# A graph layer's setup laid anew: whole loads, norms on ScalarE, counts by one-hot products, gathers in one row

## The diff under test

- `x` is loaded by four large DMAs and one small one into buffers of their own (on the ScalarE queue) and not by eight loads through two buffers. VectorE takes statistics and the inverse root (one Newton step behind ScalarE's Sqrt); ScalarE scales and shifts the rows and stores them.
- The sortedness check reads `dst` once, with one more word a row. The first `dst` of each chunk comes from the input and not from `rec`.
- The chunk counts come from one-hot matrices multiplied on TensorE and a triangular sum, where VectorE compared 1664 values sixteen times.
- The sixteen record gathers are issued in one row into sixteen buffers; the fields are split in four instructions of four records each.
- The experts' raw weights are read from the inputs, without a copy in DRAM. The batch norms are folded at the start of the loop; the bases are loaded, and the folded norms turned, after the first attention pass.

```diff
@@ sync
-            sp.dma_start(chk_a, dst.rearrange("(p n) -> p n", p=CHKP)).then_inc(sem("chk_in"), 16)
-            sp.wait_ge(sem("dve_const"), 2)
-            sp.dma_start(chk_b[0:CHKP - 1, :],
-                         dst[1:1 + (CHKP - 1) * CHKN].rearrange("(p n) -> p n", n=CHKN)).then_inc(sem("chk_in"), 16)
...
-            def load_nodes(i, h):
-
-                sp.dma_start(lnx[:, h, :, :], x[bass.ds(i * (2 * LT * P) + h * LT * P, LT * P), :].rearrange(
-                    "(t p) n -> p t n", p=P)).then_inc(sem(f"ln_ld{h}"), 16)
...
+            sp.wait_ge(sem("dve_const"), 1)
+            sp.dma_start(chk_a[:, 0:CHKN], dst.rearrange("(p n) -> p n", p=CHKP)).then_inc(sem("chk_in"), 16)
+            with nc.allow_non_contiguous_dma(reason="one word per chunk"):
+                sp.dma_start(chk_a[0:CHKP - 1, CHKN:CHKN + 1],
+                             dst[CHKN:EDGES].rearrange("(p n) -> p n", n=CHKN)[:, 0:1]).then_inc(sem("chk_in"), 16)
+                sp.wait_ge(sem("dve_const"), 3)
+                sp.dma_start(fdst[:, 0:CB - 1], dst[0:(CB - 1) * P * P].rearrange(
+                    "(j p e) -> p j e", p=P, e=P)[:, :, 0:1].rearrange("p j e -> p (j e)"),
+                             allow_slow_non_contiguous=True).then_inc(sem("fdst_in"), 16)
...
-            with sp.Fori(1, LG) as i:
-                for h in range(2):
-                    sp.wait_ge(sem(f"ln_st{h}"), DLEAD + 16 * i)
-                    load_nodes(i, h)
...
+            def keep_types(q):
+                sp.wait_ge(sem("fld_ready"), q + 1)
+                sp.dma_start(relS[4 * q * P:4 * (q + 1) * P, :].rearrange("(s p) e -> p s e", p=P),
+                             fields[:, 4 * q:4 * (q + 1), 2, :]).then_inc(sem(f"rels_out{q}"), 16)
...
+            keep_types(0)
+            sp.wait_ge(sem("rels_out0"), 16)
             load_types(0)
+            for q in range(1, 4):
+                keep_types(q)
...
-                sp.dma_start(halves(raw_s), rows(rawD[m, :, :], KH)).then_inc(sem("raw_in"), 16)
+                sp.dma_start(halves(raw_s), rows((fW1, fW2)[m // EXPERTS][m % EXPERTS, :, :], KH)
+                             ).then_inc(sem("raw_in"), 16)
@@ gpsimd
             pool.wait_ge(sem("rec_ready"), 1)
-            with pool.Fori(0, SB // 4) as i:
-                for u in range(4):
-                    wait_apart(pool, "col_ready", 8 * i + 2 * u + 2)
-                    pool.indirect_dma_start(out=irec[:, u, :], out_offset=None, in_=rec,
-                                            in_offset=bass.IndirectOffsetOnAxis(ap=colc[:, u:u + 1], axis=0)
-                                            ).then_inc(sem(f"irec_in{u}"), 16)
-            pool.wait_ge(sem("xn_ready"), 1)
+            pool.wait_ge(sem("cint_ready"), 1)
+            for n in range(SB):
+                pool.indirect_dma_start(out=irec[:, n, :], out_offset=None, in_=rec,
+                                        in_offset=bass.IndirectOffsetOnAxis(ap=cint[:, n:n + 1], axis=0)
+                                        ).then_inc(sem(f"irec_in{n // 4}"), 16)
+            pool.wait_ge(sem("fld_tp"), LEAD + SB // 2)
+            pool.wait_ge(sem("rels_out0"), 16)
+            pool.wait_ge(sem("rels_out1"), 16)
+            pool.wait_ge(sem("ln_st"), 16 * (LG + 1))
@@ scalar
+            for g in range(LG):
+                act.dma_start(lnx[g][:, 0:LT, :], x[nodes_at(g), :].rearrange("(t p) n -> p t n", p=P)
+                              ).then_inc(sem(f"ln_ld{g}"), 16)
...
-            for n, w in enumerate((fW1, fW2)):
-                act.dma_start(rawD[n * EXPERTS:(n + 1) * EXPERTS, :, :], w).then_inc(sem("setup_out"), 16)
...
+            for g in range(LG):
+                act.wait_ge(sem("ln_var"), g + 1)
+                ts = tiles_of(g)
+                act.activation(lnsq[:, ts[0]:ts[-1] + 1], lnv[:, ts[0]:ts[-1] + 1], ACT.Sqrt).then_inc(sem("ln_root"), 1)
+                act.wait_ge(sem("ln_fit"), g + 1)
+                for t in ts:
+                    act.activation(lnx[g][:, t - ts[0], :], lnx[g][:, t - ts[0], :], ACT.Identity, bias=lnb[:, t:t + 1],
+                                   scale=lnw_[:, t:t + 1]).then_inc(sem("ln_n"), 1)
+                act.wait_ge(sem("ln_n"), ts[-1] + 1)
+                act.dma_start(xnD[nodes_at(g), :].rearrange("(t p) n -> p t n", p=P), lnx[g][:, 0:LT, :]
+                              ).then_inc(sem("ln_st"), 16)
...
+            for n in range(SB):
+                act.wait_ge(sem("fld_tp"), LEAD + n + 1)
+                act.copy(table[:, :, n * P:(n + 1) * P], bank(n % 2, 0, 2 * P).rearrange("p (f e) -> p f e", f=2))
+                act.copy(places[:, n * P:(n + 1) * P], bank(n % 2, 2 * P, 3 * P)).then_inc(sem("table_cp"), 1)
@@ vector
+            def ln_stats(g):
+                dve.wait_ge(sem(f"ln_ld{g}"), 16 if g < LG - 1 else 32)
+                ts = ln_tiles(g)
+                for t in ts:
+                    link.put(dve.bn_stats(lnst[:, t - ts[0], :], lnx[g][:, t - ts[0], :]))
+                link.need()
+                for t in ts:
+                    link.put(dve.bn_aggr(lnmv[:, t, :], lnst[:, t - ts[0], :]))
...
-            for j in range(CB):
-                if j >= 2:
-                    dve.wait_ge(sem("spread"), j - 1)
-                dve.tensor_scalar(diag[:, j % 2, :], ident[:, :], tcol[:, j:j + 1], None, ALU.mult
-                                  ).then_inc(sem("diag_ready"), 1)
+            ln_inverse(0)
...
+            link(tt(moved, before, each(s_more[:, 0:TILES - 1], CB), ALU.mult))
+            link(dve.tensor_reduce(slot_c[:, 0:CB], moved.rearrange("p t c -> p c t"), AX.X, ALU.add))
...
+            link(tt(oh_high, each(slot_f[:, 1, :], SB), every(iota16[:, :], CB), ALU.is_equal))
+            tt(oh_low, each(slot_f[:, 0, :], P), every(iota_p, CB), ALU.is_equal).then_inc(sem("count_ready"), 1)
...
-            for j in range(SB):
-                link(dve.tensor_scalar(junk, PS[:, 4 * 512:4 * 512 + CB * P], step_no[:, j:j + 1], 0.0,
-                                       ALU.is_le, ALU.add, accum_out=cstep[:, j:j + 1]))
...
+            link(tt(cstep[:, :], at_k[:, :], bank(2, 128, 128 + SB), ALU.add))
+            dve.tensor_copy(cint[:, 0:SB], cstep[:, :]).then_inc(sem("cint_ready"), 1)
...
+            def split_fields(q):
+                s = slice(4 * q, 4 * (q + 1))
+                dve.wait_ge(sem(f"irec_in{q}"), 64)
+                link(dve.tensor_copy(fields[:, s, 0:3:2, :], ifld[:, s, 0:3:2, :]))
+                tt(fields[:, s, 1, :], ifld[:, s, 1, :], each(gbase[:, 1, s], P), ALU.subtract
+                   ).then_inc(sem("fld_ready"), 1)
+
+            ln_stats(1)
+            ln_stats(2)
+            ln_inverse(1)
+            ln_stats(3)
+            ln_inverse(2)
+            ln_inverse(3)
+            for q in range(4):
+                split_fields(q)
...
-            dve.wait_ge(sem("table_cp"), LEAD + SB)
...
+            dve.wait_ge(sem("table_cp"), LEAD + 4)
+            dve.wait_ge(sem("ln_n"), TILES)
+            indices(0, 0)
+            indices(1, 1)
             rel_hot(0)
             dst_hot(0)
             coefs(0)
-            indices(0, 0)
-            indices(1, 1)
...
+            fold_norms()
@@ tensor
-            for j in range(CB):
-                pe.wait_ge(sem("diag_ready"), j + 1)
-                mm(PS[:, 4 * 512 + j * P:4 * 512 + (j + 1) * P], ones[:, :], diag[:, j % 2, :]
-                   ).then_inc(sem("spread"), 1)
...
             for j in range(CB):
+                last = mm(bank(2, 0, SB), oh_low[:, j, :], oh_high[:, j, :], j == 0, j == CB - 1)
             last.then_inc(sem("count_sum"), 1)
+            pe.wait_ge(sem("count_ready"), 5)
+            mm(bank(2, 128, 128 + SB), tri, mark[:, :], True, False)
+            mm(bank(2, 128, 128 + SB), ones[:, :], mark_sum[:, :], False, True).then_inc(sem("count_sum"), 1)
```

More of the change, by code:

```diff
@@ L206, in gps_layer @@
         relhot = over("relhot", [BATCH * P], "steps", relhot_at)
[L207 to L210, removed]
+        fields = carve(SB * 4 * P, 0).rearrange("p (s f e) -> p s f e", s=SB, f=4)
+        irec = carve(SB * 4 * P, 0).bitcast(I32).rearrange("p (s n) -> p s n", s=SB)
+        ifld = carve(SB * 4 * P, 0).bitcast(I32).rearrange("p (s f e) -> p s f e", s=SB, f=4)
+        lnst = carve((LT + 1) * 6, (RING + ACCR) * C).rearrange("p (t n) -> p t n", n=6)
+        lnmv = carve(TILES * 2, (RING + ACCR) * C + 128).rearrange("p (t n) -> p t n", n=2)
+        lnv, lnsq, lny, lnt, lnu, lnw_, lnb = (carve(TILES, (RING + ACCR) * C + 256 + 64 * n) for n in range(7))
         CHKP, CHKN = 125, EDGES // 125
-        chk_a, chk_b = (carve(CHKN, t0 + n * CHKN).bitcast(I32)[0:CHKP, :] for n in range(2))
-        chk_c = carve(CHKN, t0 + 2 * CHKN)[0:CHKP, :]
+        chk_a = carve(CHKN + 1, t0).bitcast(I32)[0:CHKP, :]
+        chk_c = carve(CHKN, t0 + CHKN + 1)[0:CHKP, :]
         PADE = P - TAILE
@@ L289, in gps_layer @@
         nri = carve_s(2 * P).bitcast(I32)
+        so[0] -= 5 * 2 * P
```

(152 more changed lines are left out.)

165 lines of the change are left out of this document (64 added, 101 removed).

## The computation

```python
xn = _layernorm(x, axis=-1)                        # x: 6250 x 256
# gnn: weight = einsum('rb,bio->rio', w_comp, bases)
#      msg = (xn @ weight)[src, rel_type] * norm;  out = relu(segment_sum(msg, dst))
x = x + gnn(xn, src, dst, edge_type, edge_weight, bases, w_comp) + mix(xn, ...)
x = x + ffn(_layernorm(x), ...)   # 8 experts, 3 layers each, weighted by a softmax
```

## Baseline

| what | before |
|---|---|
| time, median of 3 | 3572.21 us (3569.09 to 3579.01) |
| the profiled execution's own time | 3572.67 us |
| its span | 3570.6 us |
| TensorE matmul busy | 2980.3 us (83%) |
| VectorE busy | 2299.2 us (64%) |
| ScalarE busy | 974.6 us (27%) |
| GpSimd busy | 2076.6 us (58%) |
| chain that ended last | TensorE 62%, DMA 13%, issue 8%, VectorE 8% |
| DMA | 858.43 MB, mean 240 GB/s |

### Its profile

How to read it: one execution, slowest core, us unless ns; L and a number is a source line. 1 busy time by engine, 2 the same in 40 slices (tenths; PEclk the granted TensorE clock), 3 DMA queues, 4 the chain that set the end, 5 groups by cost and what they waited for, 6 DMA issues and landing times.

```text
span 3570.6 us, 63811 instructions
## 1 busy us (share of the span) xinstructions
PE 2980.3 (83%) x17957; PEld 2615.0 (73%) x17957; DVE 2299.2 (64%) x6119; ACT 974.6 (27%) x1648; POOL 2076.6 (58%) x2825
## 2 busy tenths in 40 slices
PE   0159988766789889899998989999898999989878
PEld 0037777656778878788887878888787877878767
DVE  4746665767676666667666677666676766666622
ACT  0023332100113223233323323223332333323244
POOL 0046665777776666666666666666666666666500
PEclk9999999878899999999999999999999999989999
DMA  7358988877888778787878878787887877878743
GB/s 185 119 183 279 294 291 269 260 231 235 250 265 281 239 246 255 231 265 251 262 245 251 250 239 268 231 266 248 251 263 234 267 242 244 254 235 253 228 132 127
DMA packets 638581, 858.43 MB, mean 240 GB/s; under 512 B 63815, under 2 KB 515733, under 8 KB 637968
## 3 DMA queue, kind: packets, MB, share of 16 engines
q1 hardware_dynamic: 501668, 543.70, 47.2%
q0 software_dynamic: 95776, 262.27, 25.2%
q10 hardware_dynamic: 40716, 47.81, 4.1%
HBM read 547.51 MB, written 318.78 MB: 243 GB/s over the span
## 4 chain that ended last, share of the span: by engine, by line
PE 62%; DMA 13%; issue 8%; DVE 8%; POOL 3%; ACTq 2%; ACT 2%; SPq 2%; POOLq 0%; DVEq 0%
PE PS L1808 60%; DMA steps<-normed_nodes,steps 11%; POOL steps L785 3%; DVE steps L1393 2%; DVE h_low L1076 1%; PE PS L1881 1%; DVE steps L1275 1%; DVE feed L1076 1%; DVE steps L1350 1%; SPq L444 1%; ACT feed L975 1%; DMA mixbuf<-in_x_dram 1%; ACTq L1009 1%; ACTq L1003 1%; ACT h_high L974 1%
## 5 line engine op out<-in xcount | busy, mean ns | idle before, releaser
L785 POOL DMA_INDIRECT steps<-normed_nodes,steps x1968 | 1958.5, 995 | 1044.1 <-PE PS L1808 448.7
L1393 DVE SCALAR_TENSOR_TENSOR steps<-steps,PS 128x256 f32<-128x256 f32 x1968 | 943.4, 479 | 796.1 <-PE PS L1808 749.3
L1808 PE MATMUL PS<-steps 128*128 128x128 f32 x7872 | 1189.8, 289 | 273.0 <-DMA steps<-normed_nodes,steps 143.1
L1808 PEld LDWEIGHTS PS<-steps 128*128 128x128 f32 x7872 | 1088.8, 201 | 383.9 <-issue 195.7
L1808 PE MATMUL PS<-bases_s,feed 128*128 128x256 f32 x1568 | 370.6, 380 | 0.5 <-issue 0.5
L975 ACT ACTIVATE feed<-PS,bnc 128x512 f32<-128x512 f32 (+1 forms) x416 | 308.1, 752 | 174.7 <-PE PS L1808 174.5
L1350 DVE TENSOR_TENSOR steps<-steps 128x512 f32<-128x512 f32 x495 | 330.3, 688 | 4.2
L1808 PEld LDWEIGHTS PS<-bases_s,feed 128*128 128x128 f32 x1568 | 287.7, 191 | 35.4 <-issue 0.7
L974 ACT ACTIVATE h_high<-PS,bnc 128x512 fp32r<-128x512 f32 (+1 forms) x208 | 156.8, 754 | 553.7 <-PE PS L1808 442.8
L1808 PE MATMUL PS<-w_one,feed 128*128 128x256 f32 (+1 forms) x980 | 297.6, 436 | 2.2 <-issue 2.2
L1808 PE MATMUL PS<-h_high,split_in 128*128 128x512 f32 (+1 forms) x832 | 251.5, 427 | 9.8 <-ACT feed L975 9.8
(11 more groups left out here) (209 smaller groups left out, 3017.5 us busy)
## 6 DMA issues: line engine op xcount, KB each, us to landing
step_sums<-steps SPq DMA_DIRECT2D x492, 512.0 KB
split_in<-expert_split SPq DMA_DIRECT2D x104, 1024.0 KB, 7.3
feed<-step_sums SPq DMA_DIRECT2D x392, 128.0 KB
steps<-step_types SPq DMA_DIRECT2D x126, 256.0 KB
steps<-normed_nodes,steps POOLq DMA_INDIRECT x1968
w_zero<-in_L_ffn_Wo_dram SPq DMA_DIRECT2D x52, 256.0 KB
w_one<-in_L_ffn_Wo_dram SPq DMA_DIRECT2D x52, 256.0 KB
mixbuf<-mix_hidden SPq DMA_DIRECT2D x50, 256.0 KB
```

Source lines behind the costliest of these rows:

```text
L785: pool.indirect_dma_start(out=ring[:, k, :], out_offset=None, in_=xnD, in_offset=bass.IndirectOffsetOnAxis(ap=idxc[:, u, k:k + 1], axis=0) ...
L1393: dve.scalar_tensor_tensor(acc[:, k % ACCR, :], acc[:, (k - 1) % ACCR, :], keepc[:, k:k + 1], PS[:, a:a + C], ALU.mult, ALU.add).then_inc( ...
L1808: return pe.matmul(o, a, b, start=start, stop=stop)
```

## Measured

Change in run time: -2.8%.

The changed kernel takes 3473.04 us (median of 8 runs, 3462.73 to 3479.51). The kernel before took 3572.06 us beside it (8 runs). The ratio is 0.9718 with a 95% interval of 0.9703 to 0.9733, some 101 us less by the ratio and 99 us by the two medians. The forecast was 3452 us.

What follows compares the result with a forecast made beforehand. The prediction took a serial setup, not an engine, to bound the kernel ahead of the loop. Setup 229 - 108 saves 121 us; 3572 - 121 + 1 = 3452 us, range 3428 to 3480 us.

Steps and rivals of the forecast that it cites:

- a setup shortened from 229 us to 108 us: Ahead of the main loop: the serial setup before the first gather of normed rows ends earlier, saving 121 us.
- The loop unchanged: Main loop: TensorE stays 80 to 90% busy from the first gather on, and the change alters little there.
- The fear that an earlier loop would be granted a lower clock: Main loop: clock 0.91 instead of 0.951 adds about 150 us, to some 3600 us; chance of slower 0.01.
- The start of the counts and their length: Setup: counting starts at 38 us after check and first statistics, keeps 12 us, adds 9 for one-hot, ends at 59.
- Stores at 200 GB/s as the last to end: Setup's end: 6.4 MB normed rows and 4.2 MB records take 53 us after about 60 us, ending at about 108.
- 12 us for all that follows the gathers: Late setup: record gathers end at 82 us, then the last 12 us of preparation give 94 us.

## Looking back

### Why the prediction was right about the gain, and what its sum had wrong

The forecast was 3452 us in a range of 3428 to 3480 us, from 3572 us: a setup shortened from 229 us to 108 us, and a loop that stays as it is. Measured were 3473.04 us against 3572.06 us, ratio 0.9718. The direction and the place were right, the gain was over-stated by about 20 us, and the measured time lies 7 us below the upper end of the range. (The 229 us is the second gather of normed rows; the first is issued at 228.01 us before.)

**Main cause of the measured gain.** The loop cannot start before its first gather of normed rows, and that gather moved from 228.01 to 124.22 us, 103.8 us, because the setup's serial chain got shorter. The loop behind it took 3342.6 us before and 3341.2 us after at the same granted clock of 0.95, so nothing was given back there that shows above the loop's spread (3334 to 3351 us over the profiled executions of the changed kernel and its variants). Two parts of it were isolated. With the chunk counts done again by sixteen comparisons of 1664 values on VectorE, the first gather came 30.5 us later and the time rose by 31 us. With `x` loaded again group by group, each load behind the last group's store, it came 25.2 us later and the time rose by 18 us, although a stall told below had vanished with it; the stretch from the counts to the first gather grew by 46 us. These are two parts of 30.5 and 25.2 us out of 103.8 us. The rest was not isolated: before, the fold of the batch norms and four waves of record gathers held the chain from 176 to 217 us; after, the sixteen gathers are issued at 75.97 to 95.8 us beside the norm, and the fold comes in the loop. That these 41 us became hidden is read from the two traces, not shown by a run.

**The loop unchanged: right.** The fear that an earlier loop would be granted a lower clock (0.91, 150 us more) did not come: 0.95 in both.

**The start of the counts and their length: one term missing.** The sum let the counts run from 38 to 59 us. They end at 75 us. They started 7 us sooner than forecast, at 30.6 us, as the check of the order of `dst` was done at 24.3 us and not at 33. From there to the last operation 44.4 us passed; less 19.9 us of idling that is 24.5 us of work (1.2 us of it the inverse root), against 21. The idle time was missed. VectorE takes the inverse root of the first rows ahead of the counts, for that it needs ScalarE's root, and ScalarE first issues 28 weight loads, 23.6 us from 27.9 to 51.5 us. The forecast gave ScalarE no term at all, neither for the root nor for the DMAs that it issues, and its busy time (974.6 us before, 999.3 us after) does not contain these issues. With those loads issued behind the first group's norm and store, and nothing else changed, VectorE's wait vanished, the counts ended at 55 us, the first gather came at 106.66 us instead of 124.22 us, and the kernel took 3449.06 us, ratio 0.9667: 18 us less, which is nearly all of the 20 us that the forecast was off. With only VectorE's request moved behind the counts, the gather came at 111.11 us, 13.1 us earlier. So the stall is shown, and with it the missed term.

The Trainium skill, page "DMA: Bandwidth & Descriptors", section "Issuing engines are not separate DMA queues", says that issuing from several engines saves only the sequencer's time to start a DMA, "which is usually small relative to the DMA itself". That holds here for a single small DMA: a load of 8 KB took mostly 0.44 to 0.45 us to issue and 4.0 to 4.6 us (medians) to land. No run here issued the loads from another engine. What the sentence leaves open is the sum: 28 loads in a row, of 1 to 512 KB, held ScalarE's queue for 23.6 us, 0.84 us each in the mean.

**Stores at 200 GB/s as the last to end: wrong mechanism.** The sum let 10.6 MB of normed rows and records take 53 us from about 60 us on, and gave 108 us; as written, 60 + 53 is 113 us, which would have made the forecast 3457 us. No store or record gather ended the setup: the last stores of normed rows were issued at 110.42 and 110.82 us and landed 6.2 and 8.0 us later, and what released the first gather was TensorE, behind the table copies and the coefficients. Over 60 to 100 us the DMA share of the changed kernel was only 0.61 at 160 GB/s; once the stall was gone, the engines moved 281 GB/s at full share over the same stretch, and the setup still ended 17.6 us sooner. The 200 GB/s was no limit of the engines: the window it came from showed 212 GB/s at a share of 0.74. What ended last was the chain of the norm: the counts at 74.9 us, then VectorE's statistics of 37 tiles with ScalarE's scaling handed over group by group (87.8 to 110.4 us), then sixteen table copies, by turns on ScalarE and TensorE (111.9 to 122.4 us), and only then the coefficients and the first gather. The forecast had put the statistics and the scaling of three groups nowhere on the path and 12 us for all that follows the gathers, where from the first split of fields at 103.8 us to the first gather it was 20.4 us. That the run without the stall gave 106.66 us, close to the 108 us of the sum, is luck, errors that cancel, and no proof of the sum.

**The norm on ScalarE: not examined in the forecast, and no gain here.** With the root, the shift and the scaling back on VectorE, the first gather came at 115.07 us, 9 us earlier, and the kernel took 3458.41 us, ratio 0.9692. By its trace that gain is the stall's: the counts came 14.3 us earlier, but from the counts to the first gather 54.4 us passed, where it was 49.3 us with ScalarE's norm. With the weight loads moved behind the first group, ScalarE's norm came to 106.66 us. VectorE's norm with the loads moved was not measured.

**The raw weights not copied.** The forecast left this out of its sum. With the copy put back, the first gather came 11.1 us later, as a store and a load of edge types landed late beside it (VectorE waited 15.26 us for the load, GpSimd for the store, which landed at 133.54 us), while the time stayed (ratio 0.9720, interval 0.9697 to 0.9744). Whether the 11 us come back in the loop or hide in its spread stays open.

### What to carry to other kernels

Add up what an engine issues as well as what it computes: when work is moved to an engine that also starts DMAs, look at its queue rows, not at its busy share, and put the first result that another engine needs ahead of loads that nobody needs yet. The page "DMA: Bandwidth & Descriptors" of the Trainium skill, section "Rules for kernel authors", has the rule to issue a DMA early and wait late; here 28 loads issued early, ahead of a root that another engine waited for, cost 18 us, so early must be weighed against what stands behind it in the same order. And take a rate for a sum from a stretch where the DMA engines were full, not from one where they had room.

### What the runs showed of the hardware

- Issuing large loads holds the issuing engine, too: the four loads of 1.5 MB of `x` occupied ScalarE's queue from 1.80 to 22.26 us (single issues of 12.2 and 6.9 us in the chain of waits), while a load of 8 KB took 0.44 us. A store of 1.5 MB held it for 0.37 to 0.40 us in the changed kernel and for up to 4.70 us in the kernel in which VectorE asked for the root behind the counts.
- A scaling of a 128 x 256 tile took 0.50 us on ScalarE and 0.33 us on VectorE; between a root and the scaling that needs it ScalarE stood idle for 1.32 to 1.37 us in three of the four groups, in which VectorE ran six small operations; VectorE's first one started 0.03 us behind the root's end. The table load ahead of the first root took 1.28 us.
- In the setup the DMA engines moved 281 GB/s over 40 us at full share with the weight loads moved, where the same stretch of the changed kernel had shown 160 GB/s at a share of 0.61.
